# A GRU behind an attention layer: r/z sums and n sums in banks of their own, and wider input projections

**Profiler page.** The page is one execution under the profiler, slowest core; times in us unless marked ns, Lnnn a source line. Parts: engine busy times, 40 slices in busy tenths (PEclk is TensorE's granted clock), DMA queues, the critical chain, the costliest instruction groups (busy, mean ns, idle before and its releaser), DMA issues.

```text
span 949.0 us, 42709 instructions; the slowest of 8 cores (945.1 to 949.0 us)
## 1 busy us (share of the span) xinstructions
PE 885.0 (93%) x18598; PEld 490.0 (52%) x18598; DVE 494.9 (52%) x2669; ACT 447.8 (47%) x1944; POOL 193.9 (20%) x611
## 2 busy tenths in 40 slices
PE   6598979999999999999999999999999999999997
PEld 2132355555555555555555555555555555555443
DVE  3658355555555555555555555555555555555554
ACT  1245534454444445454444545454544445444443
POOL 2478721111111111111111111111111111111111
PEclk7799989999999999999999999999999999999999
DMA  7785200000000000000000000000000000000000
GB/s 125 120 181 157 101 7 3 8 4 9 3 9 3 9 4 19 4 9 3 7 4 4 8 3 19 4 8 4 9 3 9 3 4 20 3 9 4 9 2 13
DMA packets 15919, 22.01 MB, mean 23 GB/s; under 512 B 1866, under 2 KB 12786, under 8 KB 15732
## 3 DMA queue, kind: packets, MB, share of 16 engines
q1 hardware_dynamic: 15732, 19.29, 9.1%
HBM read 9.78 MB, written 1.05 MB: 11 GB/s over the span
## 4 chain that ended last, share of the span: by engine, by line
PE 60%; DVE 15%; ACT 8%; issue 2%; POOL 0%; DMA 0%; SPq 0%; DVEq 0%; ACTq 0%
PE sums L904 57%; DVE turned_r L843 5%; ACT z_triples L816 4%; DVE states L856 4%; ACT h_triples L819 4%; DVE n_pairs L843 4%; PE gi_sum L885 2%; DVE turned_z L843 2%; POOL rz_rows L755 0%; PE y_turned L897 0%; DMA even_seeds<-rz_rows 0%; PE gi_sum L880 0%; SPq L726 0%; ACT y_rows L799 0%; ACT sums L794 0%
## 5 line engine op out<-in xcount | busy, mean ns | idle before, releaser
L904 PE MATMUL sums<-whh,states 128*2 128x192 f32 x16384 | 728.8, 327 | 36.5 <-DVE states L856 28.8
L904 PEld LDWEIGHTS sums<-whh,states 128*2 128x2 f32 x16384 | 382.0, 85 | 328.7 <-DVE states L856 141.1
L814 ACT ACTIVATE r_pairs<-turned_r 128x4 f32<-128x4 f32 x512 | 90.5, 177 | 372.0 <-DVE turned_r L843 372.0
L843 DVE STREAM_TRANSPOSE turned_r<-sums 128x64 f32<-128x64 f32 x512 | 130.9, 256 | 252.1 <-PE sums L904 252.1
L762 POOL COPY h_triples<-states 128x4 f32<-128x4 f32 x512 | 98.0, 191 | 692.2 <-DVE states L856 692.2
L856 DVE TENSOR_TENSOR_SCAN states<-z_triples,h_triples 128x12 f32<-128x12 f32 x512 | 93.3, 182 | 141.8 <-ACT h_triples L819 141.8
L843 DVE STREAM_TRANSPOSE n_pairs<-sums 128x64 f32<-128x64 f32 x512 | 134.1, 262 | 0.0
L816 ACT ACTIVATE z_triples<-turned_z 128x4 f32<-128x4 f32 x512 | 106.8, 209 | 36.2
L819 ACT ACTIVATE h_triples<-n_pre 128x8 f32<-128x8 f32 x512 | 108.0, 211 | 0.0
L843 DVE STREAM_TRANSPOSE turned_z<-sums 128x64 f32<-128x64 f32 x512 | 106.2, 207 | 0.0
L852 DVE TENSOR_TENSOR_SCAN n_pre<-r_pairs,n_pairs 128x8 f32<-128x8 f32 x512 | 89.5, 175 | 0.0
(11 more groups left out here) (80 smaller groups left out, 264.4 us busy)
## 6 DMA issues: line engine op xcount, KB each, us to landing
wih<-in_wih SPq DMA_DIRECT2D x4, 768.0 KB
whh<-in_whh SPq DMA_DIRECT2D x4, 768.0 KB
keys<-q_hi SPq DMA_DIRECT2D x12, 128.0 KB, 3.6
qrys<-q_hi SPq DMA_DIRECT2D x12, 128.0 KB, 3.7
x_proj<-in_x SPq DMA_DIRECT2D x4, 256.0 KB, 3.6
keys<-q_mid SPq DMA_DIRECT2D x8, 128.0 KB, 4.5
qrys<-q_mid SPq DMA_DIRECT2D x8, 128.0 KB, 4.8
x_res<-in_x SPq DMA_DIRECT2D x2, 512.0 KB, 7.1
```

The lines of the kernel that those rows point to most:

```text
L814: act.activation(r_pairs[p][:, :, :, 1], turned_r[p][:, 0:B, :], ACT.Sigmoid).then_inc(pairs_made[p], 1)
L843: return dve.transpose(out, sums[t % 2][:, p, gate * PC * DK:gate * PC * DK + PC * DK])
L904: mm = pe.matmul(sums[t % 2][DK * j:DK * j + B, p, 0:SUMS], states[:, t, k // PC, :, k % PC, 2], whh[:, k, j, p, :], start=False, stop=(k ...
```

**Starting point.**

| what | value |
|---|---|
| time, median of 3 runs (lowest to highest) | 948.95 us (948.3 to 949.99) |
| span of the profiled execution (its slowest core, out of 945.1 to 949.0) | 949.0 us |
| TensorE matmul (PE) busy | 885.0 us, 93%, 18598 records |
| TensorE weight load (PEld) busy | 490.0 us, 52% |
| VectorE (DVE) busy | 494.9 us, 52% |
| ScalarE (ACT) busy | 447.8 us, 47% |
| GpSimd (POOL) busy | 193.9 us, 20% |
| chain that ended last | PE 60%, DVE 15%, ACT 8% |

**Reference program.**

```python
def cell(h, x):
    gi = x @ W_ih + b_ih
    gh = h @ W_hh + b_hh
    i_r, i_z, i_n = jnp.split(gi, 3, axis=-1)
    h_r, h_z, h_n = jnp.split(gh, 3, axis=-1)
    r = jax.nn.sigmoid(i_r + h_r)
    z = jax.nn.sigmoid(i_z + h_z)
    n = jnp.tanh(i_n + r * h_n)
    h_new = (1.0 - z) * n + z * h
    return (h_new, h_new)
...
x = x + attention(x, cond_2048, Wq, Wo)
x = x + GRU over the steps of x, from h = cond_2048
```

**Modification.** The sums of r and z get banks of their own (`rz_sums`, two), and n's sums one bank (`n_sums`) that opens anew in every step, without a seed. Each part's n is multiplied behind its r and z. b_hn becomes a slot of the scan, which runs over three elements per feature instead of two. The projections of r and z are made in one piece of 256 columns per block of 16 steps, those of n in pieces of 128 steps instead of 64, and they lie on 76 of the steps. `turned_r` moves from PSUM to SBUF.

```diff
-PC = KF // PARTS
+CUT = (2, 2)
+FIRST_K = (0, CUT[0])
+PART_OF = [p for p in range(PARTS) for _ in range(CUT[p])]
 CH = P // B
 CHUNKS = D // CH
 CB = CH * B
 GATES = 3
-SUMS = GATES * PC * DK
-RZ_PART = 2 * PC * DK
 RZ = 2 * T
+RZ_W = [2 * DK * c for c in CUT]
+RZ_AT = [512 - RZ_W[0], 512]
+RZ_ALL = sum(RZ_W)
+N_W = [DK * c for c in CUT]
+N_AT = [0, N_W[0]]
+SUMS = RZ_ALL + sum(N_W)
 BLOCK = DK // B
 BLOCKS = D // BLOCK
+N_STEPS = 128
+N_CHUNKS = D // N_STEPS
...
-FIRST_SHARES = rz_shares(0, (WHOLE, WHOLE)) + [("n", 0, m, CB) for m in range(KF)]
+FIRST_SHARES = [("rz", 0, 0)] + [("n", 0, m) for m in range(KF)]
 SHARES = list(FIRST_SHARES)
-for n in range(1, BLOCKS):
-    chunk, m = (n - 1) // KF + 1, (n - 1) % KF
-    SHARES += rz_shares(n, (WHOLE, HALVES)) + [("n", chunk, m, CB)] if chunk < CHUNKS else rz_shares(n, (HALVES, HALVES))
-AHEAD = len(FIRST_SHARES) + 1
-FILL_AT = dict(enumerate((i, f) for i in range(AHEAD, len(SHARES)) for f in range(KF)))
+FILL_AT = {}
+for block in range(BLOCKS - 1):
+    SHARES.append(("rz", block + 1, 0))
+    FILL_AT |= {BLOCK * block + 2 * f: (len(SHARES) - 1, f) for f in range(KF)}
+    chunk, m = block // KF + 1, block % KF
+    if chunk < N_CHUNKS:
+        SHARES.append(("n", chunk, m))
+        FILL_AT |= {BLOCK * block + 2 * KF + 1 + 2 * f: (len(SHARES) - 1, f) for f in range(KF)}
...
-    sums = [ps(f"sums_{i}", (P, PARTS, 512)) for i in range(2)]
+    turned_r = [sb(f"turned_r_{p}", [P, DK, CUT[p]]) for p in range(PARTS)]
+    turned_z = [sb(f"turned_z_{p}", [P, DK, CUT[p]]) for p in range(PARTS)]
+    r_triples, z_triples, h_triples, n_pre = ([sb(f"{g}_{p}", [P, B, CUT[p], 3]) for p in range(PARTS)]
+                                              for g in ("r_triples", "z_triples", "h_triples", "n_pre"))
+    rz_sums = [ps(f"rz_sums_{i}", (P, 1024)) for i in range(2)]
+    n_sums = ps("n_sums")
...
-            act.activation(sums[t % 2][:, :, 0:SUMS], seeds[n % 2][:, at, :, :], ACT.Copy).then_inc(seeded, 1)
+            act.activation(rz_sums[t % 2][:, RZ_AT[0]:RZ_AT[0] + RZ_ALL], seeds[n % 2][:, at, :], ACT.Copy).then_inc(seeded, 1)
...
-            dve.wait_ge(sums_done[p], t + 1)
-            turn(turned_r[p][:, :, :].rearrange("p o c -> p c o"), t, p, 0).then_inc(r_turned[p], 1)
-            turn(n_pairs[p][:, t:t + DK // B, :, :, 0].rearrange("p s b c -> p c (s b)"), t, p, 2).then_inc(pairs_made[p], 1)
-            turn(turned_z[p][:, :, :].rearrange("p o c -> p c o"), t, p, 1).then_inc(z_turned[p], 1)
+            w = DK * CUT[p]
+            dve.wait_ge(rz_done[p], t + 1)
+            turn(turned_r[p][:, :, :], rz_sums[t % 2][:, RZ_AT[p]:RZ_AT[p] + w]).then_inc(r_turned[p], 1)
+            turn(turned_z[p][:, :, :], rz_sums[t % 2][:, RZ_AT[p] + w:RZ_AT[p] + 2 * w]).then_inc(z_turned[p], 1)
+            dve.wait_ge(n_done[p], t + 1)
+            dve.transpose(n_triples[p][:, t:t + DK // B, :, :, 0].rearrange("p s b c -> p c (s b)"),
+                          n_sums[:, N_AT[p]:N_AT[p] + w]).then_inc(pairs_made[p], 1)
             dve.wait_ge(pairs_made[p], 2 * (t + 1))
-            dve.tensor_tensor_scan(flat(n_pre[p]), flat(r_pairs[p]), flat(n_pairs[p][:, t, :, :, :]), 0.0,
+            dve.tensor_tensor_scan(flat(n_pre[p]), flat(r_triples[p]), flat(n_triples[p][:, t, :, :, :]), 0.0,
...
-        def recur(t, p, k):
+        def h_of(t, k):
+            p = PART_OF[k]
+            return states[p][:, t, :, k - FIRST_K[p], 2]
+        def recur_rz(t, p, k):
+            at = RZ_AT[p] - RZ_AT[0]
             for j in range(KF):
-                mm = pe.matmul(sums[t % 2][DK * j:DK * j + B, p, 0:SUMS], states[:, t, k // PC, :, k % PC, 2],
-                               whh[:, k, j, p, :], start=False, stop=(k == KF - 1), skip_group_check=True)
+                mm = pe.matmul(rz_sums[t % 2][DK * j:DK * j + B, RZ_AT[p]:RZ_AT[p] + RZ_W[p]], h_of(t, k),
+                               whh[:, k, j, at:at + RZ_W[p]], start=False, stop=(k == KF - 1), skip_group_check=True)
             if k == KF - 1:
-                mm.then_inc(sums_done[p], 1)
+                mm.then_inc(rz_done[p], 1)
+        def recur_n(t, parts, k):
+            at, end = N_AT[parts[0]], N_AT[parts[-1]] + N_W[parts[-1]]
+            for j in range(KF):
+                mm = pe.matmul(n_sums[DK * j:DK * j + B, at:end], h_of(t, k), whh[:, k, j, RZ_ALL + at:RZ_ALL + end],
+                               start=(k == 0), stop=(k == KF - 1), skip_group_check=True)
+            if k == KF - 1:
+                mm.then_inc(n_done[parts[0]], 1)
...
-            recur(t, 0, 0)
-            recur(t, 0, 1)
-            recur(t, 1, 0)
+            recur_rz(t, 0, 0)
+            recur_rz(t, 0, 1)
+            wait(pe, pairs_made[1], 2 * t)
+            recur_n(t, (0, 1), 0)
+            recur_n(t, (0,), 1)
+            recur_rz(t, 1, 0)
             wait(pe, state_made[1], t)
-            recur(t, 0, 2)
-            recur(t, 0, 3)
-            recur(t, 1, 1)
-            recur(t, 1, 2)
-            recur(t, 1, 3)
+            recur_rz(t, 0, 2)
+            recur_rz(t, 0, 3)
+            recur_n(t, (0,), 2)
+            recur_n(t, (0,), 3)
+            recur_rz(t, 1, 1)
+            recur_rz(t, 1, 2)
+            recur_rz(t, 1, 3)
+            pe.wait_ge(pairs_made[0], 2 * (t + 1))
+            recur_n(t, (1,), 1)
+            recur_n(t, (1,), 2)
+            recur_n(t, (1,), 3)
```

More of the change, by code:

```diff
@@ L56 @@
 GATES = 3
-SUMS = GATES * PC * DK
-RZ_PART = 2 * PC * DK
 RZ = 2 * T
+RZ_W = [2 * DK * c for c in CUT]
[4 more added lines that the diff above has]
+SUMS = RZ_ALL + sum(N_W)
 BLOCK = DK // B
 BLOCKS = D // BLOCK
+N_STEPS = 128
+N_CHUNKS = D // N_STEPS
 Y_LAG = 4
 LOADS = [range(0, 3), range(3, 6), range(6, 8)]
-WHOLE, HALVES = [(0, RZ_PART)], [(0, RZ_PART // 2), (RZ_PART // 2, RZ_PART // 2)]
-def rz_shares(block, parts):
-    return [("rz", block, RZ_PART * p + at, width) for p, cuts in enumerate(parts) for at, width in cuts]
-FIRST_SHARES = rz_shares(0, (WHOLE, WHOLE)) + [("n", 0, m, CB) for m in range(KF)]
+FIRST_SHARES = [("rz", 0, 0)] + [("n", 0, m) for m in range(KF)]
 SHARES = list(FIRST_SHARES)
-for n in range(1, BLOCKS):
-    chunk, m = (n - 1) // KF + 1, (n - 1) % KF
-    SHARES += rz_shares(n, (WHOLE, HALVES)) + [("n", chunk, m, CB)] if chunk < CHUNKS else rz_shares(n, (HALVES, HALVES))
-AHEAD = len(FIRST_SHARES) + 1
-FILL_AT = dict(enumerate((i, f) for i in range(AHEAD, len(SHARES)) for f in range(KF)))
+FILL_AT = {}
[6 more added lines that the diff above has]
+        FILL_AT |= {BLOCK * block + 2 * KF + 1 + 2 * f: (len(SHARES) - 1, f) for f in range(KF)}
 EVACUATE_AT = {t + 1: i for t, (i, f) in FILL_AT.items() if f == KF - 1}
-BIAS_AT = {t + 1: SHARES[i][1] for t, i in EVACUATE_AT.items()
-           if SHARES[i][0] == "rz" and SHARES[i][2] + SHARES[i][3] == PARTS * RZ_PART}
+BIAS_AT = {t + 1: SHARES[i][1] for t, i in EVACUATE_AT.items() if SHARES[i][0] == "rz"}
 def shares_until(kind, n):
@@ L601, in __init__ @@
         self.wih = sb("wih", [P, KF, GATES * T])
[L602 to L612, removed]
+        self.whh = sb("whh", [P, KF, KF, SUMS])
+        h0 = sb("h0", [P, KF, B])
+        bias_in = sb("bias_in", [P, KF])
+        bias_hn = sb("bias_hn", [P, KF])
+        biases_rz = sb("biases_rz", [P, 2, RZ_ALL])
+        zeros = sb("zeros", [P, 512], BF16)
+        seeds = sb("even_seeds", [P, BLOCK, RZ_ALL])
+        self.tiles = h0, bias_in, bias_hn, biases_rz, zeros, seeds
         self.loaded, self.zeroed = (ctx.enter_context(nc.semaphore(n)) for n in ("gru_loaded", "gru_zeroed"))
-        self.loads = 2 * KF + 3 + KF
+        self.loads = 2 * KF + 4
     def load_weights(self, sp, io, tiles):
@@ L620, in load_weights @@
             out, name = ((self.wih, "wih"), (self.whh, "whh"))[which]
-            flat = out[:, k, :] if which == 0 else out[:, k, :, :, :].rearrange("p j h n -> p (j h n)")
+            flat = out[:, k, :] if which == 0 else out[:, k, :, :].rearrange("p j n -> p (j n)")
             sp.dma_start(flat, io[name][P * k:P * k + P, :]).then_inc(self.loaded, 16)
     def load(self, sp, io):
-        h0, bias_n, biases_rz, _, _, seed_n = self.tiles
-        for tile, name in ((biases_rz[:, :, :], "b_rz"), (bias_n[:, :], "b_in"), (h0[:, :, :, :], "h0")):
+        h0, bias_in, bias_hn, biases_rz, _, _ = self.tiles
+        for tile, name in ((biases_rz[:, :, :], "b_rz"), (bias_in[:, :], "b_in"), (bias_hn[:, :], "b_hn"),
+                           (h0[:, :, :], "h0")):
             sp.dma_start(tile, io[name]).then_inc(self.loaded, 16)
[L629 to L633, removed]
     def zero(self, pool):
-        _, _, _, zeros, seeds, seed_n = self.tiles
-        pool.memset(seed_n[:, :, :], 0.0).then_inc(self.zeroed, 1)
-        pool.memset(seeds[:, :, :, :], 0.0).then_inc(self.zeroed, 1)
+        _, _, _, _, zeros, seeds = self.tiles
+        pool.memset(seeds[:, :, :], 0.0).then_inc(self.zeroed, 1)
         pool.memset(zeros[:, :], 0.0).then_inc(self.zeroed, 1)
@@ L661, in each @@
```

(154 more changed lines are left out.)

**Predicted.** The prediction took the recurrence's loop between TensorE and VectorE as the bound: 3.13 to about 3.05 us per step, 20 us less, against some 10 us for fills and 3 us for first projections, giving 938 us, range 895 to 990.

**Outcome.** The kernel now needs 10.9% more time.

The changed kernel takes 1051.93 us (1050.3 to 1057.32), the kernel before beside it 949.45 us: a ratio of 1.109, 95% interval 1.107 to 1.111. The forecast was 938 us, 895 to 990.

The account below looks back on a forecast made before the run.

Parts of the forecast that it names:

- A step is a loop through TensorE and VectorE of 3.13 us: Recurrence: each step alternates TensorE products and VectorE turns and scans in 3.13 us; TensorE's 16 passes nearly fill it.
- A narrow pass: Recurrence: 24 of 60 products have 64 columns; if 85 ns weight loads limit passes, twelve add 0.38 us of TensorE per step.
- The forecast's way to the slow side: Strongest way to a slowdown: a narrow pass takes 0.11 us, TensorE needs 3.2 us per step, kernel about 1000 us.
- The loop gives back 0.21 us: Ahead of the first turn: n's columns leave, so two tiles cost about 0.43 us where they cost 0.64.
- The 0.13 us that the forecast had the loop lose to narrow products: On the loop: two tiles of narrow products, if held to the weight load's length, add 0.13 us per step.
- VectorE's two stretches of the loop: VectorE still makes three turns and two scans per half in series, so 1.14 and 1.09 us hardly shrink.
- The fills: Projections between steps: wider ones save TensorE some 30 us, but 76 steps delayed 0.2 us each cost some 10 us.
- The wider first projections: Projections at the kernel's start: being wider, they add about 3 us.
- The sum: Whole kernel: 20 us less from the loop, some 10 us for fills and 3 us for first projections, giving 938 us.

**Why the prediction was wrong.**

The main cause of the slowdown is the number of TensorE's instructions. The change cuts the recurrence of a step from 32 products into 60, for the same columns (each of the four column quadrants counted). Each float32 product is two pairs of weight load and matmul, so a step went from 64 to 120 pairs, and TensorE's instructions arrive in blocks of 128 pairs, one every 3.7 us where they are what is waited for. With the input projections a step uses some 0.95 block (the trace has about 122 pairs per step), 3.5 us, while the chain from state to state needs 3.12. The cause is shown from both sides: with one n product cut in every quadrant, so four products more per step and the same columns, the changed kernel took 1107.1 us; with two n products joined, so four fewer, 988.3. The kernel before, with each product merely halved, took 1138.3 us in one run instead of 950.

Point by point:

- *A step is a loop through TensorE and VectorE of 3.13 us, with TensorE nearly full beside it.* Right for the kernel before. The forecast took from this that only columns and the length of a pass matter to TensorE, and never counted its instructions. That is the step that failed: the sum has no term for them, and the missing term is about 0.4 us per step, over 100 us in all. The stalls of the changed kernel that no semaphore explains came to 113.9 us in the recurrence. With 12 products per step left out it needs only 0.77 block per step, has no such stall there, and took 942.5 us instead of 1051.9; that kernel also has less for TensorE to do, but of the full one's 255 rounds from state to state, the 20 shortest last 3.11 to 3.12 us as well.
- *A narrow pass (64 columns in four quadrants side by side) can't be shorter than the 85 ns of its weight load, 0.38 us more of TensorE per step, and at 0.11 us a pass the kernel takes about 1000 us.* Wrong. Four narrow passes in a row took 0.22 us, 0.055 each, just their columns' share. The forecast's way to the slow side, about 1000 us, so comes near the measured time for a reason that did not act.
- *The loop gives back 0.21 us, as n's columns leave the stretch ahead of the first turn.* Right where it was said: without stalls the first turn (VectorE's transpose of r's sums) starts 0.69 us after the loads instead of 0.90. The 0.13 us that the forecast had the loop lose to narrow products did not occur.
- *VectorE's two stretches of the loop, 1.14 us (a half's turns and scans) and 1.09 us (the other half's), hardly shrink.* They grew, to 1.23 and 1.20 us, read without stalls in the changed kernel with 12 products left out. The order of the turns went from r, n, z to r, z, n. Before, z's turn (0.21 us) was the last and the scan followed 0.21 us after its start; now n's is the last, it takes 0.26 us, and the scan that reads it starts 0.30 us after its start. This is read from the rows; no run put the old order of the turns back. So the loop went from 3.13 to 3.12 us, not to 3.05: even with 12 products left out and no stall, the changed kernel was only 0.8% faster than the kernel before (942.5 against 950.4 us). What all 60 products would take without the limit, no run shows.
- *The fills (projections between the steps) save TensorE some 30 us by being wider, but fall on 76 steps and cost 0.2 us each there, some 10 us.* The saving is right: all matmuls of the projections kept TensorE busy for 63.1 us instead of 90.8. The cost was not seen. With 12 products left out, rounds with a fill and rounds without took 3.12 us alike, though TensorE has room to spare there; in the changed kernel 9 of its 20 shortest rounds hold a fill.
- *The wider first projections cost 3 us.* On TensorE they did take longer, 9.0 us instead of 6.7. But behind them it waited 0.63 us for the seeds of the sums, where it had waited 4.67, so the recurrence's first product started 10.9 us after the first projection instead of 11.7, and the first half's first state ended at 138.5 us instead of 142.5. Of these 4 us, 1.5 lay ahead of the projections already.
- *The sum.* The stated terms, 20 us less, 10 and 3 us more, lead from 949 to 942 us and not to 938; 76 fills at 0.2 us are 15 us and not 10; and 30 us of TensorE don't mostly pay for 0.38 us per step, which is 97 us. These slips did not make the difference: the narrow passes cost no such time, and the fills no such delay.

The Trainium skill's page "Runtime: NRT & Kernel Launch", section "Instruction fetch mechanics", says that an engine's instructions are refilled in blocks of 16 KiB, 256 instructions each. The traces agree: stalls 256 instructions apart, and packets of 16 KB. The same section holds the fetch to be mostly hidden. The kernel before agrees (a packet every 5.69 us, and no such stall in its steps after 200 us); the changed kernel does not (113.9 us of stalls in its recurrence), and the measurement decides.

**What to carry to other kernels.**

Count TensorE's instructions per stretch of time, not only its columns: in these kernels, where 256 of them (128 pairs, 64 float32 products) lasted less than about 3.7 us, the supply set the pace, and cutting products for a better order cost more than the order brought. In the profile this showed as waits of the weight loads that no semaphore explains ("issue"), a fixed number of instructions apart, at no wait of the program. And before an operation is moved to the end of a chain, look at which one now stands last before the consumer: here n's turn, which had lain beside another one, was paid for once it came last (0.30 us to the scan, where the last turn had cost 0.21).

**What the runs showed of the hardware.**

The pace of the blocks was the same, 3.69 to 3.74 us, in four kernels with different work, order and waits. Where the kernel waited for it, a packet started about 1.1 us after a stall had ended, took about 1.1 us itself (1.6% of the 16 engines' 1051.7 us, shared by 248 packets), and the next stall ended about 1.4 us after that. For one block of the changed kernel: the stall over at 641.93 us, the packet from 643.05 to 644.03, the next stall over at 645.40. This looks as if the next block is asked for only when TensorE enters the one in hand; what the time before and after the packet goes on, no trace here shows, and it stays open. A busy share of 1.6% gives no hint of the limit: the instructions are on their way for less than a third of the 3.7 us, and most of the rest is delay.

In the changed kernel four quadrants side by side took a record of 64 columns every 0.22 us / 16 = 13.8 ns, each with a weight load of its own that lasts 85 ns. Loads of that length were hidden in that stretch, where instructions were there.
